# Unused mask products on TensorE in layer 0 of a two-layer transformer kernel

**Profile.** The page is one execution under the profiler, slowest core; times in us unless marked ns, Lnnn a source line. Parts: engine busy times, 40 slices in busy tenths (PEclk is TensorE's granted clock), DMA queues, the critical chain, the costliest instruction groups (busy, mean ns, idle before and its releaser), DMA issues. The chain is left out here.

```text
span 1147.7 us, 21153 instructions
## 1 busy us (share of the span) xinstructions
PE 946.2 (82%) x6577; PEld 747.5 (65%) x6577; DVE 697.0 (61%) x2192; ACT 456.6 (40%) x1120; POOL 454.5 (40%) x479
## 2 busy tenths in 40 slices
PE   5769739759899899889889988786959999999970
PEld 2326626636757667657657668685958989889860
DVE  3753805724856746756747745588738766666645
ACT  2323214234354343253353434353636555455530
POOL 0412114122243442461451444543126566666660
PEclk9758959969989968889789898797989999999995
DMA  9940952930000000010110101652265666666657
GB/s 364 366 159 28 321 202 70 315 129 1 7 25 32 33 31 26 33 42 15 49 35 13 45 31 58 232 210 82 84 210 107 116 118 125 114 117 125 119 80 227
DMA packets 68665, 129.01 MB, mean 112 GB/s; under 512 B 7984, under 2 KB 58928, under 8 KB 67136
## 3 DMA queue, kind: packets, MB, share of 16 engines
q1 hardware_dynamic: 40352, 48.60, 13.7%
q0 software_dynamic: 20736, 28.85, 13.1%
q10 hardware_dynamic: 7472, 50.22, 12.8%
HBM read 91.95 MB, written 75.42 MB: 146 GB/s over the span
## 5 line engine op out<-in xcount | busy, mean ns | idle before, releaser
L760 POOL DMA_INDIRECT ffn_sums<-tile_y,tile_index x112 | 174.9, 1562 | 137.4 <-ACT tile_y L1001 109.2
L1979 PE MATMUL psum<-moe_weights,hT_ffn_high 128*128 (+1 forms) x576 | 134.6, 357 | 18.1 <-DVE hT_ffn_low L1530 17.8
L1235 DVE TENSOR_REDUCE minus_max<-psum 128x2 f32<-128x512 f32 (+1 forms) x192 | 119.1, 682 | 34.6 <-PE psum L1831 27.1
L657 POOL TENSOR_TENSOR hid_low<-hid,hid_high 128x256 fp32r<-128x256 f32 x64 | 46.8, 732 | 221.2 <-ACT hid_high L812 221.2
L716 POOL TENSOR_SCALAR_AFFINE_SELECT probs<-probs 128x512 f32<-128x512 f32 x128 | 82.1, 655 | 96.2 <-ACT probs L942 72.1
L686 POOL DMA_INDIRECT expert_rows<-token_rows,places x96 | 99.3, 1034 | 50.7 <-DVE places L1418 26.4
L1979 PEld LDWEIGHTS psum<-moe_weights,hT_ffn_high 128*128 128x128 f32 x576 | 93.5, 195 | 25.5 <-issue 19.7
L942 ACT ACTIVATE probs<-psum 128x1024 f32<-128x1024 f32 x64 | 65.6, 1025 | 111.4 <-PE psum L1899 111.3
L1979 PE MATMUL psum<-moe_weights,hid_high 88*128 (+1 forms) x576 | 106.2, 308 | 0.3 <-DVE hid_low L1358 0.3
L1530 DVE TENSOR_TENSOR hT_ffn_low<-psum,hT_ffn_high 128x256 fp32r<-128x256 f32 x128 | 54.1, 422 | 81.2 <-ACT hT_ffn_high L1009 80.9
L1899 PE MATMUL psum<-q_stack,k_stack 26*128 26x512 f32 x128 | 56.3, 524 | 55.9 <-issue 37.2
(11 more groups left out here) (264 smaller groups left out, 2281.0 us busy)
## 6 DMA issues: line engine op xcount, KB each, us to landing
expert_rows<-in_padrows ACTq DMA_DIRECT2D x8, 4608.0 KB, 32.7
tile_rows<-expert_rows SPq DMA_DIRECT2D x112, 144.0 KB, 2.3
acc_rows<-ffn_sums SPq DMA_DIRECT2D x16, 256.0 KB, 6.0
moe_raw<-in_moe ACTq DMA_DIRECT2D x3, 1216.0 KB, 11.7
moe_raw<-in_moe ACTq DMA_DIRECT2D x2, 1824.0 KB, 14.0
setup_area<-in_wmod SPq DMA_DIRECT2D x2, 1536.0 KB, 12.8
moe_raw<-in_moe ACTq DMA_DIRECT2D x1, 2432.0 KB, 26.3
ffn_sums<-in_padrows ACTq DMA_DIRECT2D x1, 2048.0 KB, 31.4
```

The costliest lines, as they stand in the source:

```text
L657: po.tensor_tensor(HL[i][:, :], HB[i][:, :], HH[i][:, :].bitcast(F32), ALU.subtract)\
L760: po.indirect_dma_start(acc[i % 2][:, :], bass.IndirectOffsetOnAxis(ap=IX[:, i:i + 1], axis=0), YS[:, i % 4, :], None, compute_op=ALU.add) ...
L1235: dve.tensor_reduce(to, B_MAX[gg].rearrange("p (r t) -> p r t", r=REP if u == 0 else 2), AX.X, ALU.max, negate=True).then_inc(s["max_done" ...
L1979: ins = mm(out, x(k, xs_), w(k, ws), start=(first and n == 0), stop=(last and n == 5), skip_group_check=True)
```

**Old kernel.**

| | before |
|---|---|
| time, median of 3 runs | 1155.79 us |
| lowest and highest run | 1142.73 and 1159.71 us |
| profiled execution: time, span | 1149.41 us, 1147.7 us |
| granted TensorE clock, mean of the span | 0.877 |
| PE (matmul) busy | 946.2 us, 82% |
| DVE busy | 697.0 us, 61% |
| ACT busy | 456.6 us, 40% |
| POOL busy | 454.5 us, 40% |

**Computes.**

```python
h = _layernorm(x) * (1 + ca) + sa
q = (h @ Wq).reshape(8, 256, 32, 8).transpose(0, 2, 1, 3)     # k, v: 8 heads each, repeated 4 times
scores = einsum('bhtd,bhsd->bhts', rope(q), rope(k))
scores = where(causal, -inf, scores)
ctx = einsum('bhts,bhsd->bthd', softmax(scores / sqrt(8)), v)
x = x + ga * (ctx @ Wo)
h = _layernorm(x) * (1 + cb) + sb
x = x + gb * (fwht(silu(h @ W1.T) * (h @ W3.T)) @ W2.T)       # hidden width 1024
...                                                           # layer 1
```

**Modification.**

`keep_busy(bank, n)` issues `n` products of the bf16 identity with the causal mask, 512 columns each, into a bank whose content nobody needs any more. It is called for a turn at these places: 4 products after `scores(2)`, once the first maximum of that step is taken; 6 before the first probability step, once the first of the last four maxima is taken; and in probability steps 6 and 7 into `GUP[1]`: 1 and 4 ahead of the scores, 2 and 2 ahead of `pv`, and 3 after `pv` of step 7. That is 22 products in a turn. All but the six are left out in the first turn, which has no feed-forward part. The bank `GUP[1]` is taken once six of the eight hidden tiles are done. The results of these products are never read.

```diff
+                def keep_busy(bank, n):
+
+                    for _ in range(n):
+                        mm(bank.rearrange("p (r s) -> p r s", r=REP), IDB[:, :], spread(mk, 1, REP), start=True, stop=True,
+                           skip_group_check=True)
+
                 for n in range(6):
                     scores(n)
+                    if n == 2 and jf is not None:
+                        wait(pe, s["max_done"], b, 3 * KV, 4 * n + 1)
+                        keep_busy(B_MAX[0], 4)
...
                     if g == 0:
+                        wait(pe, s["max_done"], b, 3 * KV, 3 * KV - 3)
+                        keep_busy(B_MAX[0], 6)
                         wait(pe, s["max_done"], b, 3 * KV, 3 * KV)
                     if g % 4 == 0:
                         wait(pe, rows_in[c], b, 32, 32)
+                    if g >= KV - 2 and jf is not None:
+                        if g == KV - 2:
+                            wait(pe, s["hid"], jf, HT, HT - 2)
+                        keep_busy(GUP[1], 1 if g == KV - 2 else 4)
                     wait(pe, s["exp_done"], b, 2 * KV, 2 * g - 1 if g else 0)
...
                     if g == 0:
                         maxT(1)
+                    if g >= KV - 2 and jf is not None:
+                        keep_busy(GUP[1], 2)
                     if g:
                         pv(g - 1)
+                    if g == KV - 1 and jf is not None:
+                        keep_busy(GUP[1], 3)
```

**Estimate beforehand.** TensorE was taken to bound the kernel. Gains of 13.5 us and 6 us from less half-clock time, against 6 us for products filling no idle time, gave net 13.5 us: 1142 us, range 1125 to 1157 us.

**After the run.** New time over old: 1.0116, so slower.

The changed kernel took 1168.87 us (median of 4 runs, 1160.93 to 1180.58), the kernel before 1157.75 us (median of 4, the three above and one on the same chip). The ratio is 1.0116 with a 95% interval of 1.0062 to 1.0170: 1.2% slower, where 1.2% faster was forecast. All ratios here leave out runs more than 1.5% above the fastest of the same kernel (in this comparison the one of 1180.58 us and the one of 1161.77 us), while the medians take all runs.

The account below looks back on a forecast made before the run.

Parts of the forecast that it names:

- The added products put 0.9 us into the 1.40 us in mid-maxima.: Mid-maxima: about 0.9 us of added work fits into TensorE's 1.40 us of idle time, so little of it delays anything.
- Six in ten of the after-maxima time at half goes, worth 0.39 us each.: After the maxima stage: six in ten of some 58 us at half clock goes, giving 13.5 us back.
- Four in ten of the other 38 us go, 6 us back; the twelve products cost about 1 us a turn.: Other half-clock time: 6 us back; products filling no idle time, mainly in the last two steps, cost 6 us.
- The opposite side in the prediction: Last steps: clock falls as before, twelve products at half push `pv` and context chain 1.5 to 2 us a turn, 1167 us.

**Why the prediction was wrong.**

**The outcome and its main cause.** The change made the kernel 1.2% slower (interval 0.6 to 1.7%) because its four products in the middle of the maxima stage come after TensorE's idle time instead of in it, and because, with the six at the end of that stage, the clock's fall lands just ahead of probability steps 2 and 3, through which it then stays at half. It lands there in the routing wait: at the end of step 1 a piece of layer 1 needs counts that VectorE has not finished, and TensorE, now early, idles 2.5 us for them. Leaving out only those four products took the kernel from 1168.9 to 1140.5 us, 1.4% faster than before. Of these 28 us, 8 to 13 us are their own price: alone they cost 0.68%, and with the routing wait filled 1.1%. The other 16 us or so are long stretches at half clock, which went when the routing wait was filled with ten further unused products (1.0116 to 0.9974). Each ratio has an interval of 0.3 to 0.5% to either side, so this split is rough. In the traces, over the last five turns, the maxima stage grew by 1.4 us a turn and probability steps 0 to 3 by 2.7 us, while in four of them the turn's end shrank by 2.2 us: 7.0 + 13.5 - 8.8 = 11.7 us, close to the difference of the medians (11.1 us).

**"The added products put 0.9 us into the 1.40 us in mid-maxima."** This failed. The idle time was read as room for anything, but these products wait for a maximum that VectorE takes only after a hidden tile and a piece of the residual. TensorE idled 1.91 us first, and the next piece of the feed-forward part (`down`), which before followed the scores of step 2 after 1.40 us, followed them after 2.61 us. The maxima stage grew from 33.6 and 35.2 us (without and with a short fall of the clock) to 34.9 and 36.5 us. The short fall came all the same, in three of the last five turns as before.

**"Six in ten of the after-maxima time at half goes, worth 0.39 us each."** This is the step that failed most, in both parts. The six products did fill their idle time (1.88 to 0.32 us), and the clock held there. But TensorE, now at full clock, reached the routing wait 2.5 us too early, idled for VectorE, and the clock fell there instead. Steps 0 to 3 of the last five turns had 57 us at half before and 57.5 us after, by the granted clock of their windows: none went. And where the half clock lies sets what it costs. In steps 0 and 1 it cost little, since VectorE's routing counts end those steps: in one turn they took 10.0 us at half before and 8.6 us at full after, and steps 0 to 3 with the clock never low took 17.3 us against 18.3 us with 10 us at half. That is 0.1 us for each us at half. Steps 0 to 3 of one turn of the kernel before, with 6.8 us at half in them, took 16.9 us, no more than at full clock. In steps 2 and 3, where at half clock TensorE was busy without a break, 13.9 us at a clock of 0.52, 13.3 us of it at half, stand against 8.8 us at full: 0.38 us for each. The rate of 0.39 us had been taken from step 1 at half against step 4 at full, and was applied to all time at half. That same step 1 took 6.39 us at half before and 6.26 us at full after, as the wait for VectorE took up what the clock gave back.

**"Four in ten of the other 38 us go, 6 us back; the twelve products cost about 1 us a turn."** Right in direction, too small: with the twelve products of the last two probability steps alone the kernel took 0.9896 of the time before, 12 us less. In the last five turns the clock was at half for about 27 us from step 4 to the end of the turn before, and for 0.3 us after. In these turns the products lie in idle time, such as the 1.14 us ahead of the scores of step 7. In the second turn, where the clock had not been low in this stage, they cost 2 us (19.3 to 21.2 us at full clock), so in that turn the price was there, and twice what was forecast; in later turns it was more than paid back.

**The opposite side in the prediction** (the clock falls as before and the twelve products push the chain, 1167 us) named the measured time for a wrong reason; that its number is near 1168.9 us is luck. The twelve were the good part.

**What is chance.** The profiled executions differ by 28 us at the end of the last turn, and 16.6 us of them lie ahead of the fourth turn, where after waits for loads the clock stayed at half for about 24 us in two turns instead of about 10 us. The kernel with all 22 products and the routing wait filled has the same work up to there and began its fourth turn at 286.9 us, the changed kernel at 301.6 us, the kernel before at 285.0 us. So this part belongs to the single execution. By the mean clock (0.879 in the profiled run, 0.892 in two of the others) the others had about 30 us less at half, as much as these two turns had too much; that is an estimate, as only one trace was kept. Whether the six products make such a start likelier is open: the kernel without the four began its fourth turn at 299.3 us and the same one with the routing wait filled at 290.1 us, but the six alone at 285.7 us, and kernels without the six at 283.2 to 286.0 us. With the six alone four of ten runs took 1169.6 to 1178.5 us and six 1147.0 to 1157.6 us, so part of what the six do differs from run to run.

**What stays open.** Why the fall at the routing wait lasts through steps 2 and 3 with all 22 products in four turns of five, but comes inside step 1 or lasts only 3.4 us without the four, was not isolated. A shift of the routing wait by the four products' 1.4 us, against the moment at which the clock falls, fits the traces, but no run delayed that stage by other means. That tenths of a microsecond can decide is seen in the kernel before and in the one with the four alone: in the last five turns of each, the eight falls that began at most 1.9 us after the start of step 0 ended in step 1, after 6.8 or 10.2 us, while the two that began 2.0 and 2.1 us after it lasted 20.5 us, through steps 2 and 3. But falls at the same place after the routing wait (0.7 to 0.9 us into step 2) lasted 3.4 us in some turns and 13.7 us in others, so the place in the program alone does not decide it.

**What to carry to other kernels.**

A product that only keeps TensorE busy must be ready before the idle time starts: look up in the other engine's timeline when the event it waits for comes, not only how long TensorE idles. Filling one wait makes the engine arrive earlier at the next, so list all waits up to the end of the stage that needs the full clock, and fill the last one ahead of the stage in which the clock, once low, stays low in the trace. Price time at half clock stage by stage: where another engine ends the stage it is nearly free, and removing it brings nearly nothing.

**What the runs showed of the hardware.**

A busy TensorE did not always get its clock back. In steps 2 and 3 of one turn of the changed kernel it was busy for all of 13.90 us at a granted clock of 0.52 (the level of 1.2 GHz nearly throughout). In these steps score products of 26 rows and 512 columns, `pv` products with weights of 32 columns, `down` products of 128x256, six to a step, and four transposes alternate. It came back to 1.00 only while the 128x256 products of `kv` ran at the end of step 3. The Trainium skill, page "TensorE: Matmul & The Clock Gate", section "What's actually happening", says that throttled is the default state and that activity releases the throttle. This trace does not bear that out for busy time as the profile shows it: 13.90 us of it passed at 0.52, nearly all at half. Idle times of 1.9 us and 2.5 us stood ahead of falls, and so did shorter ones: 1.40 us in mid-maxima in the kernel without the four (ended at 473.30 us, clock 0.51 from 474 to 475 us), and 0.37, 1.14 and 0.66 us within 5 us at the end of a turn of the kernel before (the last ended at 512.77 us, clock 0.51 from 513 to 514 us).

The first fall after a wait of 2.5 us lasted either 3.4 us or 13.7 us in the same code, which makes 4 to 5 us of difference in a single turn. That may be a part of why kernels whose falls lie just ahead of steps 2 and 3 spread widely between runs (the six products alone: 1147.0 to 1178.5 us) and one with hardly any there does not (routing wait filled, without the four: 1139.3 to 1141.9 us in four runs). It is not shown, and cannot be all: the kernel with all 22 products and the routing wait filled has no such fall in the last five turns of its trace either, and its ten runs spread from 1133.9 to 1154.8 us.
